# A fourth buffer for stacked keys, and two value projections placed earlier in the self-attention part

### Which function is being tuned?

```python
# x: (4, 256, 128) f32, ctx_1024: (4, 1601, 128) f32, 16 heads of 8
def _L0_attn_ref(h, ...):             # chunks of 128 rows
    s_intra = einsum('bhctd,bhcsd->bhcts', q, k) * scale
    intra = einsum('bhcts,bhcsd->bhctd', softmax(s_intra), v)
    inter = ...                       # softmax over the chunks' mean keys, times mean values
    return (intra + inter) @ wo.T + bo
def _L0_xattn_ref(query, key, value, ...):
    q, k, v = query @ Wq + bq, key @ Wk + bk, value @ Wv + bv
    attn = softmax(einsum('bhqd,bhkd->bhqk', q, k) / sqrt(8))
    return einsum('bhqk,bhkd->bhqd', attn, v) @ Wo + bo
def _L0_ffn_ref(x, ...):              # 8 experts, the best 2 of each row, and a shared one
    ...
x = _layernorm(x + _L0_attn_ref(x, ...))
x = _layernorm(x + _L0_xattn_ref(x, ctx_1024, ctx_1024, ...))
x = _layernorm(x + _L0_ffn_ref(x, ...))
```

### What does the change do?

`kst` gets a fourth slot that shares its memory with nothing. The second head group of each four uses it (`SLOT_OF`), so the second group's stack no longer waits until the self part's last scores are done, and its constant rows are written by GpSimd in tick 6. The loads of the later groups can run one group further ahead, and their places in SyncE's program move. In the job lists, values 3 stands ahead of `turn_n` in tick 3, values 4 ahead of `turn_x` in tick 4, keys 5, values 5 and keys 6 move up by one tick, and values 6 moves from the cross part (step 4) to tick 8. With the lists, the ring banks of the jobs change too.

```diff
--- before.py
+++ after.py
@@ -37,7 +37,8 @@
 TICKS = U // 2
 STEPS = G * KT
 ALL = B * STEPS
-SLOTS = 3
+SLOTS = 4
+SLOT_OF = (0, 3, 1, 2)
 NP = 8
 KP = 4
 O_BANK, RING, NRING = 4, 5, 3
@@ -49,12 +50,12 @@
     0: [("values", 0), ("means", 0), ("means", 1), ("bv",), ("inter",), ("keys", 1)],
     1: [("inter_exp",), ("values", 1), ("keys", 2)],
     2: [("values", 2), ("keys", 3), ("turn_o", 1, 0)],
-    3: [("turn_n", 1, 0), ("values", 3), ("out", 1, 0)],
-    4: [("norm1",), ("keys", 4), ("turn_o", 1, 1), ("turn_x", 0)],
-    5: [("queries", 0), ("turn_n", 1, 1), ("values", 4), ("bound", 0), ("out", 1, 1)],
-    6: [("gap", 0), ("keys", 5), ("turn_o", 1, 2)],
-    7: [("turn_n", 1, 2), ("values", 5), ("out", 1, 2)],
-    8: [("exact2", 0), ("keys", 6), ("turn_o", 1, 3)],
+    3: [("values", 3), ("turn_n", 1, 0), ("out", 1, 0)],
+    4: [("norm1",), ("keys", 4), ("turn_o", 1, 1), ("values", 4), ("turn_x", 0)],
+    5: [("queries", 0), ("turn_n", 1, 1), ("keys", 5), ("bound", 0), ("out", 1, 1)],
+    6: [("gap", 0), ("values", 5), ("turn_o", 1, 2)],
+    7: [("keys", 6), ("turn_n", 1, 2), ("out", 1, 2)],
+    8: [("exact2", 0), ("values", 6), ("turn_o", 1, 3)],
 }
 ON_SCALAR = 6
 
@@ -73,7 +74,8 @@
     for n in range(6, 4 * B):
         if n > 6:
             add((7 * n - 37) // 2 if n < 12 else 34 + 6 * (n - 12), "keys", n)
-        add((7 * n - 33) // 2 if n < 12 else 37 + 6 * (n - 12), "values", n)
+        if n > 6:
+            add((7 * n - 33) // 2 if n < 12 else 37 + 6 * (n - 12), "values", n)
     for b in range(1, B):
         add(3 + 9 * b, "turn_x", b)
         add(5 + 9 * b, "queries", b)
@@ -358,8 +360,8 @@
 
             def load_group(q):
                 b, g = divmod(q, G)
-                s = q % SLOTS
-                if 0 < q < SLOTS:
+                s = SLOT_OF[q % SLOTS]
+                if 2 <= q < SLOTS:
                     sp.wait_ge(s1_scored, U)
                 if q >= SLOTS:
                     sp.wait_ge(scored, KT * (q - SLOTS + 1))
@@ -436,27 +438,29 @@
             load_ctx(2)
             stack_first_queries()
             stack_shifts(0)
+            load_group(1)
             store_keys(4)
             store_keys(5)
             exact_keys(0)
             sp.wait_ge(shift_split, 1)
             copy_ones(1)
-            load_group(1)
+            load_group(2)
             store_keys(6)
             copy_ones(2)
-            load_group(2)
+            load_group(3)
             store_keys(7)
             load_ctx(3)
             store_keys(8)
-            load_group(3)
+            store_keys(9)
             stack_queries(1)
             stack_shifts(1)
-            for n in range(9, 12):
-                store_keys(n)
             load_group(4)
+            store_keys(10)
+            store_keys(11)
+            load_group(5)
             exact_keys(1)
             store_keys(12)
-            load_group(5)
+            load_group(6)
             for n in range(13, 16):
                 store_keys(n)
             until_filled(sp, ("keys", 4 * B - 1), ("values", 4 * B - 1))
@@ -474,10 +478,11 @@
                 if q == 11:
                     stack_queries(3)
                     stack_shifts(3)
-                load_group(q)
                 if q == 6:
                     exact_keys(2)
                     sp.wait_ge(shift_split, 3)
+                else:
+                    load_group(q)
             for b in range(B):
                 until_normed(sp, 3, b)
                 sp.dma_start(out[b * S:(b + 1) * S].rearrange("(t p) d -> p t d", p=128), xs[:, 2 * b:2 * b + 2, :]).then_inc(stored, 16)
@@ -682,13 +687,13 @@
                 issued[0] = m + 1
                 q, k = divmod(m, KT)
                 b, g = divmod(q, G)
-                s = q % SLOTS
+                s = SLOT_OF[q % SLOTS]
                 if k == 0:
-                    pe.wait_ge(kst_ready[s], 16 * PARTS * PARTS * (q // SLOTS + 1) + (16 if s else 0))
+                    pe.wait_ge(kst_ready[s], 16 * PARTS * PARTS * (q // SLOTS + 1) + (16 if s in (1, 2) else 0))
                 if k == 0 and g == 0:
                     pe.wait_ge(q_stacked[b % 2], 16 * (PARTS * PARTS + PARTS) * (b // 2 + 1))
-                if m == 0:
-                    pe.wait_ge(k_rows, 1)
+                if k == 0 and q < 2:
+                    pe.wait_ge(k_rows, q + 1)
                 if m < 2:
                     pe.wait_ge(s1_exp, U - 1 + m)
                 else:
@@ -1442,6 +1447,9 @@
                     inter_mix(2)
                 if w == 4:
                     inter_mix(3)
+                if w == 6:
+                    po.memset(kst_w[0:EXTRA, 3 * SLOT_W:4 * SLOT_W], MINUS_ONES).then_inc(k_rows, 1)
+                    po.wait_ge(k_rows, 2)
             for m in range(LAST):
                 if m == 30:
                     for b in range(1, B):
```

### What did one profiled run look like?

How to read it: one execution, slowest core, us unless ns; L and a number is a source line. 1 busy time by engine, 2 the same in 40 slices (tenths; PEclk the granted TensorE clock), 3 DMA queues, 4 the chain that set the end, 5 groups by cost and what they waited for, 6 DMA issues and landing times.

```text
span 420.0 us, 10014 instructions
## 1 busy us (share of the span) xinstructions
PE 383.4 (91%) x3951; PEld 264.1 (63%) x3951; DVE 185.0 (44%) x532; ACT 272.5 (65%) x349; POOL 94.3 (22%) x214
## 2 busy tenths in 40 slices
PE   5798887999899999999999999999899999979993
PEld 2686665565455554667677666766576565767792
DVE  2767765566715251322222433211332412267775
ACT  3775656576787778878677677778677687621220
POOL 8939736421201003000000303000030210012300
PEclk9999999899999999999999999999999999999997
DMA  7311755675643539645436424143333000000000
GB/s 232 118 60 60 102 114 125 89 186 173 160 71 83 92 126 235 146 81 105 99 63 84 65 39 80 24 66 46 45 51 53 0 14 2 2 0 2 12 2 12
DMA packets 22711, 32.76 MB, mean 78 GB/s; under 512 B 2712, under 2 KB 15960, under 8 KB 22616
## 3 DMA queue, kind: packets, MB, share of 16 engines
q1 hardware_dynamic: 22256, 31.91, 37.0%
q10 hardware_dynamic: 408, 0.20, 0.2%
HBM read 23.58 MB, written 5.44 MB: 69 GB/s over the span
## 4 chain that ended last, share of the span: by engine, by line
PE 76%; issue 8%; ACT 7%; DVE 7%; DMA 1%; DVEq 0%; ACTq 0%; SPq 0%
PE ps L712 23%; PE ps L697 19%; PE ps L741 12%; PE ps L752 6%; ACT probs L971 6%; PE ps L588 3%; PE ps L536 2%; PE ps L528 2%; PE ps L600 1%; PE ps L492 1%; DVE mid L1307 1%; PE ps L629 1%; PE ps L612 1%; ACT mid L935 1%; DMA xsT<-in_xT 1%
## 5 line engine op out<-in xcount | busy, mean ns | idle before, releaser
L971 ACT ACTIVATE probs<-ps 128x1024 f32<-128x1024 f32 (+1 forms) x208 | 201.2, 1024 | 71.0 <-PE ps L697 70.5
L697 PE MATMUL ps<-qst,kst 96*128 96x256 bf16 (+1 forms) x832 | 112.8, 274 | 6.0 <-ACT probs L971 5.3
L712 PE MATMUL ps<-probs,vst 128*9 128x256 f32 (+1 forms) x1664 | 104.0, 383 | 2.0 <-issue 1.8
L697 PEld LDWEIGHTS ps<-qst,kst 96*128 96x128 bf16 (+1 forms) x832 | 75.2, 99 | 46.9 <-ACT probs L971 26.9
L741 PE MATMUL ps<-xsT,late 128*128 128x256 f32 x288 | 73.0, 384 | 4.0 <-DVE mid L1307 2.7
L712 PEld LDWEIGHTS ps<-probs,vst 128*9 128x9 f32 (+1 forms) x1664 | 39.2, 91 | 48.2 <-issue 18.8
L1307 DVE SCALAR_TENSOR_TENSOR mid<-mid,ps 128x512 f32<-128x512 f32 x36 | 24.8, 688 | 78.2 <-ACT mid L935 78.2
L741 PEld LDWEIGHTS ps<-xsT,late 128*128 128x128 f32 x288 | 50.1, 190 | 12.3 <-DVE mid L1307 3.6
L318 POOL TENSOR_TENSOR root<-rstd 128x2 f32<-128x2 f32 x30 | 5.9, 196 | 222.0 <-DVE rstd L1171 215.0
L935 ACT ACTIVATE mid<-ps 128x512 f32<-128x512 f32 x36 | 21.6, 599 | 30.9 <-PE ps L741 30.9
L752 PE MATMUL ps<-late,mid 128*128 128x128 f32 x288 | 39.2, 277 | 1.4 <-DVE mid L1313 1.0
(11 more groups left out here) (156 smaller groups left out, 312.3 us busy)
## 6 DMA issues: line engine op xcount, KB each, us to landing
kst<-key_parts SPq DMA_DIRECT2D x144, 100.1 KB
key_parts<-late SPq DMA_DIRECT2D x12, 300.0 KB, 4.6
late<-in_w_moe SPq DMA_DIRECT2D x9, 384.0 KB, 7.1
late<-in_ctxT SPq DMA_DIRECT2D x4, 800.5 KB, 12.0
qst<-qparts SPq DMA_DIRECT2D x33, 64.0 KB
key_parts<-late SPq DMA_DIRECT2D x4, 300.8 KB, 5.3
kst<-kst SPq DMA_DIRECT2D x2, 300.4 KB
xsT<-in_xT SPq DMA_DIRECT2D x1, 512.0 KB, 3.6
```

What stands on the lines that cost most here:

```text
L697: last = pe.matmul(ps[0:LK[k], 2 * (m % 2) + j // 2, (j % 2) * S:(j % 2 + 1) * S], kst[0:ROWS, s, j, 128 * k:128 * k + LK[k]], qst[0:ROWS, ...
L712: last = pe.matmul(ps[32 * j:32 * j + VW, O_BANK, 0:S], vst[0:LK[k], b, k, HG * g + j, :], probs[0:LK[k], m % NP, j * S:(j + 1) * S], star ...
L971: sc.activation(probs[0:LK[k], m % NP, :], ps[0:LK[k], 2 * (m % 2):2 * (m % 2) + 2, :].rearrange("p b n -> p (b n)"), ACT.Exp, scale=SCALE ...
```

### How long did it take before?

| what | value |
|---|---|
| median of 3 runs | 424.61 us |
| the three runs | 422.1, 424.61, 424.84 us |
| the profiled execution: its own time | 422.17 us |
| its span in the profile | 420.0 us |
| TensorE matmul busy | 383.4 us, 91% |
| ScalarE busy | 272.5 us, 65% |
| VectorE busy | 185.0 us, 44% |
| GpSimd busy | 94.3 us, 22% |
| chain of waits that ended last, by engine | PE 76%, issue 8%, ACT 7%, DVE 7%, DMA 1% |
| granted TensorE clock, mean | 0.991 |

### What did the forecast say?

TensorE was taken to set the pace where the change acts. Plus 1.7 (ring wait), plus 0.3 (keys 5), minus 1.06 (values 6) made about plus 1 us; predicted 425.2 us, range 422.0 to 428.0, within 1% with 0.87.

### What happened to the run time?

The edit cost 1.2% of the run time.

| kernel | median | runs | ratio to the kernel before |
|---|---|---|---|
| before | 424.73 us | 422.1 to 425.07 | 1 |
| changed | 428.82 us | 428.38 to 429.28 | 1.0119 (1.0073 to 1.0164) |

The changed kernel is slower: the ratio is 1.0119, and the medians are 4.1 us apart. The two profiled executions differ by more, 429.28 against 422.17 us and 427.1 against 420.0 us of span, because the profiled execution of the kernel before is a quick one of its runs. In 51 further executions that kernel took from 421.5 to 428.7 us, and once 435.2 us, so a pair of traces tells where time goes and only the ratios tell how much. The ratios leave out executions that stand over 1.5% above the quickest of their kernel; the medians do not.

What follows compares the result with a forecast made beforehand.

Steps and rivals of the forecast that it cites:

- The fourth slot brings nothing on the path.: Second group's load: starting it earlier gains nothing, since the first steps on that stack, 12 and 13, stand without a wait.
- Plus 1.7 us: Tick 4, ahead of `turn_x`: TensorE loses some 1.7 us until VectorE has divided the first `turn_o`, freeing its bank.
- VectorE's keys 5, now ahead of the bound, may add 0.3 us.: Self part: keys 5, moved ahead of the bound in VectorE's order, may add 0.3 us.
- Minus 1.06 us for the work out of the cross part.: Cross part: moving values 6 out takes about 1.06 us of TensorE work from the full stretch.
- The half clock as the way to be slower: After `turn_x`'s wait, some 2.4 us idle: lower clock costs 4 us more, 430 us; slower by over 1%, chance 0.08.

### Why was the prediction wrong?

The prediction was 425.2 us, within 422 to 428: no change beyond 1%. (Its sum of about plus 1 us, on the median of 424.61, gives 425.6.) Measured were 428.82 us, a ratio of 1.0119 (1.0073 to 1.0164). The main cause is the new order of the self part's jobs: it makes `turn_x`, the transposes of the first normed batch, wait for VectorE to empty a bank of the ring of three, and it brings keys 6 and values 6 in ahead of the first cross scores and of VectorE's judgement of the shifts, without which no cross exponential starts. With the old lists and the fourth slot the kernel took 423.19 us (0.9987), with the new lists and three slots 428.63 us (1.0092). Moving values 4 ahead of `turn_o` in tick 4 brought the ratio from 1.0119 to 1.0036, moving keys 6 back behind the judgement and values 6 back into the cross part to 1.0040, both edits together to 0.9980. That is about 0.8% each and 1.4% in sum, with intervals of 0.3 to 0.45% on either side of each ratio. Moving the write of the slot's constant rows alone gave 0.8% too (1.0038), so such single shares overlap and do not add up.

In the traces the changed kernel is 7.06 us behind at the scores of step 12: 2.64 us at `turn_x` (47.65 to 50.29), 1.52 us more on the way to the first cross scores, 3.14 us more on the way to the scores of step 6, and 0.24 us less from there. Against this stood the prediction's sum of plus 1.7, plus 0.3 and minus 1.06 us.

- **"The fourth slot brings nothing on the path."** Right. The load is issued at 61.96 us instead of 68.93, its stack is first used at about 86 us in the kernel before, where TensorE did not wait for it, and the slot alone gave 0.9987 (0.9951 to 1.0023).
- **"Plus 1.7 us" for the ring wait ahead of `turn_x`.** Right in mechanism. In the changed kernel `turn_x` waits for VectorE's first division of `turn_o`, which ends at 50.14 us. Giving the bank three places before it to values 4 instead made `turn_x` start 1.25 us earlier in the trace, and the kernel 0.8% quicker across the runs. The other 1.4 us of the 2.64 are not the ring's: two kernels that run the same program up to there, both with values 4 ahead of `turn_o`, had `turn_x` at 49.04 us in an execution with a spell at the half clock in tick 3 and at 47.61 in one without. The changed kernel's trace has that spell and the trace before has not; the prediction had no term for it.
- **"VectorE's keys 5, now ahead of the bound, may add 0.3 us."** At most small: with both repairs and keys 5 still early it takes 20.48 us from `turn_x` to the first cross scores, and 20.94 in the kernel before.
- **"Minus 1.06 us for the work out of the cross part."** Mis-sized. From the scores of step 6 to those of step 12 it is 7.94 us before (78.32 to 86.26) and 7.70 us after (85.62 to 93.32): 0.24 us gained. Without values 6 TensorE finished early and waited 0.31 us for the exponentials. A stretch in which TensorE is busy all the time is not bound by it alone, and what is taken out here met the next limit. And the work had only moved: in tick 8 it took 1.13 us of TensorE, ahead of the first cross scores.
- **The step that failed: the sum stopped at tick 5.** The prediction followed keys 5 and put down nothing for keys 6 and values 6 in ticks 7 and 8. The same lists put keys 6 ahead of the residual, the norm and the judgement in VectorE's order. Two things wait for these. The second half of the last `turn_o` needs the bank that the residual empties, and waited 0.58 us for it. The first cross exponential needs the judgement: it started 2.13 us behind the start of its scores, against 0.64 before, and TensorE stood 2.18 us behind it, against 0.68. With keys 6 and values 6 moved back, the way from `turn_x` to the first cross scores fell from 22.46 to 20.44 us and the exponential's 2.13 us to 0.73; what of this is keys 6 and what is values 6 was not separated. 1.3 us of the exponential's delay is a collision that the prediction had not looked for: GpSimd's write of the new slot's constant rows (2.76 us from 67.52 us) and VectorE's cast of keys 6 (2.76 us from 67.75 us, elsewhere 0.37). Written two ticks earlier, the cast took 0.37 us and the exponential started 0.86 us behind its scores. The Trainium skill says in "SBUF — State Buffer", section "Who interferes with whom", that VectorE and GpSimd share one pair of ports as an exclusive lock, and that a cast whose operands meet certain conditions can enter the mode that takes it, so that the other "fully blocks". The trace agrees: the cast ends 0.23 us behind the write.
- **The half clock as the way to be slower.** It was named with 430 us, but behind the wait ahead of `turn_x`. There the idle time was 0.79 us and not the 2.4 us of the prediction, and the granted clock stayed at 1.00 from 46 to 60 us; that 430 us lies near the measured time is luck. The spell came behind the wait for the judgement. Between 74 and 86 us the granted clock was 0.57 in the mean, where the kernel before had such a spell only from 74 to 78 us. From the first cross scores to the scores of step 6 it took 12.87 us (72.75 to 85.62) and 9.73 before (68.59 to 78.32), 3.14 us more. 1.5 us of that is TensorE's longer wait for the exponential; the rest holds the clock and later waits, which were not separated. In the kernel with both repairs this stretch also took 12.27 us, with a spell at the half clock, and the median was not higher than before, so the length of this stretch in one trace does not tell what a kernel loses.

What stays open is the price of the collision by itself. With the write moved the ratio was 1.0038 (1.0007 to 1.0068) against 1.0119, but with no write at all, and three slots, 1.0092 (1.0051 to 1.0132). In the traces of these two the exponential starts equally late, 0.86 us behind its scores. The new lists with four slots and the constant rows written at the start of the kernel would settle it; it was not tried.

### What carries over to other kernels?

Where several engines walk one list of jobs, moving a job on one engine moves it on all: go through the list once for each engine, to the end of the part and not to the first wait that is found, and write down what each later job is needed for. With a ring of banks, also ask of every job that follows which job now stands one ring length ahead of it and which engine empties that one. Fill a wait of an idle engine with work whose other halves, copy and split, do not fall on the engine that it is waiting for, and book moved work where it lands as well as where it leaves.

The idle time that a view gives ahead of an operation is not its delay: it also holds the time in which nothing was there to be done. Measure the delay from the moment at which the operation's other input began or was ready, in both kernels.

### What was not expected of the hardware?

A spell at the half clock comes and goes in the same place of the same program. Up to tick 3 the kernel with the fourth slot and the old lists runs the same matmuls as the kernel before, but the scores at 41 us took 3.19 us in its trace and 2.06 us in the other's; this is the kernel before, PE:

```profile
41.05 2.06 PE L588 MATMUL ps<-kst 64*128 64x128 f32 x32
```

Its `turn_x` was only 0.18 us late (47.83 against 47.65 us), because the wait of 1.72 us that the kernel before has ahead of it took the delay up. With the new lists and values 4 ahead of `turn_o` there is less slack: the two executions that differ in no edit up to there, with 3.68 and 2.06 us for these scores, had `turn_x` 1.43 us apart. Six of the eight traces have the spell, that of the kernel before has not, so part of what separates the traces is this and not the change; how often each kernel has it was not measured. Over 51 further executions of the kernel before the mean granted clock was 0.974 to 0.993. The Trainium skill says in "TensorE: Matmul & The Clock Gate", section "What's actually happening", that the number of slow matmuls at a kernel's start varies from run to run of one kernel; the traces here show such a difference in the middle of one, with 3.19 and 2.06 us for the same 32 matmuls.

A write of 24 partitions by GpSimd holds up a VectorE cast of 400 elements until it ends. In the two kernels in which they met, the cast took 2.68 and 2.76 us and ended 0.22 and 0.23 us behind the write. Where the write meets the norm's small operations, the addition of a constant to 2 elements takes 1.11, 1.12 or 0.57 us instead of 0.17, and ends 0.02 or 0.03 us behind the write. In the same write the norm's addition of two tensors and its statistics kept their lengths (0.42, 0.49 and 0.25 us).
